# Post-norm recurrent block: the last block taken out of the loop and sent through the feed-forward part in 96 and 32 tokens

## The edit

The loop on TensorE and VectorE ends one pair of blocks earlier, and the last block is written out behind it. In the last block nothing is prepared for a block 32 (no x part, no padding of x, no 33rd copy). The mix of the last block is made in two parts: rows 0 to 95 (steps 0 to 11) behind step 12, rows 96 to 127 in another bank behind the last tanh. First norm, turn, copy, gate, tanh, up and the products run for 96 tokens and then for 32; gate and tanh take the three hidden tiles of a part at once, and only the late hid is made tile by tile. VectorE puts the early moments ahead of block 30's gt, and the early x1 between that gt and hid; block 30's last norm comes in pieces, its y behind all of hid. The warming matmuls go from nine calls of 512 columns to one of 512 in step 15 and three of 384 ahead of the last residual.

```diff
+EARLY = 96
+LATE = BLK - EARLY
+TAIL_WARM = 3
...
-        last_gate = [pre[0], pre[1], gate_ps]
+        late_mix = pre[0][EARLY:BLK, 0:D]
+        late_x1T = pre[0][:, D:D + LATE]
+        late_gate, late_up = pre[1], mix_bank[0]
         last_down = warm_ps
-        last_up = [up_ps, mix_bank[0], mix_bank[1]]
...
-            copy_x(NBLK, 0)
-            for n in range(3):
-                pool.wait_ge(var_ready, n + 1)
-                nc.gpsimd.tensor_tensor(root[:, n:n + 1], var_eps[:, n:n + 1], minus_half[:],
+            for at, (n, a, b) in enumerate(((0, 0, EARLY), (0, EARLY, BLK), (1, 0, BLK), (2, 0, BLK))):
+                pool.wait_ge(var_ready, at + 1)
+                nc.gpsimd.tensor_tensor(root[a:b, n:n + 1], var_eps[a:b, n:n + 1], minus_half[a:b, :],
                                         ALU.pow).then_inc(root_ready, 1)
...
-            for j in range(HT):
-                gate_tanh(LAST, j, gate_ps=last_gate[j], tile=j)
+            act.wait_ge(gate_ready, LAST + 1)
+            nc.scalar.activation(th[:, :, 0:EARLY], gate_ps[:, 0:HT * BLK].rearrange(
+                "p (j n) -> p j n", j=HT)[:, :, 0:EARLY], TANH, scale=0.5).then_inc(th_ready, 1)
+            act.wait_ge(gate_ready, LAST + 2)
+            nc.scalar.activation(th[:, :, EARLY:BLK], late_gate[:, 0:HT * LATE].rearrange(
+                "p (j n) -> p j n", j=HT), TANH, scale=0.5).then_inc(th_ready, 1)
...
+            def mm_part(out, lhsT, rhs, tiles, start, stop):
+                for c in tiles:
+                    last = nc.tensor.matmul(out[c:c + COLS, :], lhsT[:, c:c + COLS], rhs,
+                                            start=start, stop=stop, skip_group_check=True)
+                return last
...
-            with nc.tensor.Fori(1, NBLK // 2) as j:
-                period(j * 2, 0)
+            period(2, 0)
+            with nc.tensor.Fori(1, NBLK // 2 - 1) as j:
                 period(j * 2 + 1, 1)
+                period(j * 2 + 2, 0)
+            for i in range(STEPS):
+                chain_step(LAST, i, 1)
...
+                if i == 12:
+                    mm_part(mix(1), h[:, 1, :], WoC_T[:], early_tiles, start=False,
+                            stop=True).then_inc(mix_ready, 1)
+                if i == 13:
+                    up(2)
+                if i == 14:
+                    residual(LAST - 1)
+                if i == 15:
+                    keep_warm(WARM)
             pe.wait_ge(h_ready, SEQ)
-            mix_h(1)
-            residual(LAST - 1)
+            mm_part(late_bank, h[:, 1, :], WoC_T[:], late_tiles, start=False,
+                    stop=True).then_inc(mix_ready, 1)
+            pe.wait_ge(x1_ready, LAST + 1)
+            mm(x1T(1)[:, 0:EARLY], x1[:, 1, :], ident[:, 0:EARLY], start=True,
+               stop=True).then_inc(x1T_ready, 1)
             for j in range(HT):
                 down(LAST - 1, j)
...
+            early(gate_ps, gate_w[0], 0)
+            early(gate_ps, gate_w[1], 1)
+            early(gate_ps, gate_w[2], 2).then_inc(gate_ready, 1)
+            early(up_ps, up_w[0], 0)
+            pe.wait_ge(x1_ready, LAST + 2)
+            mm(late_x1T, x1[:, 1, :], ident[:, EARLY:BLK], start=True, stop=True).then_inc(x1T_ready, 1)
+            early(up_ps, up_w[1], 1)
+            early(up_ps, up_w[2], 2).then_inc(up_ready, 1)
+            pe.wait_ge(x1T_copied, LAST + 2)
+            late(late_gate, gate_w[0], 0)
...
+            late(late_up, up_w[2], 2).then_inc(up_ready, 1)
             for _ in range(TAIL_WARM):
-                keep_warm(512)
-            turn_x1(LAST, 1)
-            keep_warm(512)
-            for j in range(HT):
-                gate(LAST, j, gate_ps=last_gate[j], each=True)
-            for j in range(HT):
-                up(j, up_ps=last_up[j], each=True)
+                keep_warm(384)
             mm(last_down[:, 0:D], x1_T[:], ident[:], start=True, stop=False)
...
             dve.wait_ge(mix_ready, LAST + 1)
+            last_moments(0, first, mix(1)[first, :])
+            centred = last_centre(0, first, mix(1)[first, :])
+            gated = gated_tiles(LAST - 1)
+            last_out(x1[first, 1, :], 0, 0, first, centred, x1_ready)
+            hidden_tiles(LAST - 1, gated)
+            dve.wait_ge(mix_ready, LAST + 2)
+            last_moments(0, late, late_mix)
+            dve.wait_ge(x1T_ready, LAST + 1)
+            nc.vector.tensor_copy(x1_T[:, 0:EARLY], x1T(1)[:, 0:EARLY]).then_inc(x1T_copied, 1)
+            centred = last_centre(0, late, late_mix)
+            last_out(x1[late, 1, :], 1, 0, late, centred, x1_ready)
             dve.wait_ge(down_ready, LAST)
+            last_moments(1, every, down_ps[:, 0:D])
+            dve.wait_ge(x1T_ready, LAST + 2)
+            nc.vector.tensor_copy(x1_T[:, EARLY:BLK], late_x1T).then_inc(x1T_copied, 1)
+            other = last_centre(1, every, down_ps[:, 0:D])
...
```

More of the change, by code:

```diff
@@ L38 @@
             (X_EARLY * BLK, SEQ * BATCH)]
-TAIL_WARM = 8
+EARLY = 96
+LATE = BLK - EARLY
+TAIL_WARM = 3
 WARM = 512
@@ L59, in sem @@
             return ctx.enter_context(nc.semaphore(name))
-        x_sb = sb("x_sb", [D, SEQ * BATCH + BLK])
+        x_sb = sb("x_sb", [D, SEQ * BATCH])
         wc = sb("wc", [D, 4 * D + 2])
@@ L203, in _ @@
             nc.gpsimd.memset(out_bias[:], 0.0).then_inc(consts_ready, 1)
-            nc.gpsimd.memset(x_sb[:, SEQ * BATCH:], 0.0).then_inc(consts_ready, 1)
             nc.gpsimd.memset(minus_half[:], -0.5).then_inc(consts_ready, 1)
-            pool.wait_ge(consts_ready, 6)
+            pool.wait_ge(consts_ready, 5)
             pool.wait_ge(aws_loaded, 32)
@@ L261, in chain_tanh, with gate_tanh @@
                                      z(k, i, parity), TANH).then_inc(h_ready, 1)
-            def gate_tanh(k, j, gate_ps=gate_ps, tile=0):
-                act.wait_ge(gate_ready, k + 1 + tile)
+            def gate_tanh(k, j):
+                act.wait_ge(gate_ready, k + 1)
                 nc.scalar.activation(th[:, j, :], gate_ps[:, j * BLK:(j + 1) * BLK], TANH,
@@ L333, in turn_x1, with gate @@
                    stop=True).then_inc(x1T_ready, 1)
-            def gate(k, j, gate_ps=gate_ps, each=False):
+            def gate(k, j):
                 pe.wait_ge(x1T_copied, k + 1)
@@ L338, in gate, with up @@
                           start=True, stop=True)
-                if each or j == HT - 1:
+                if j == HT - 1:
                     last.then_inc(gate_ready, 1)
-            def up(j, up_ps=up_ps, each=False):
+            def up(j):
                 last = mm(up_ps[:, j * BLK:(j + 1) * BLK], wgu[:, HIDDEN + j * D:HIDDEN + (j + 1) * D],
                           x1_T[:], start=True, stop=True)
-                if each or j == HT - 1:
+                if j == HT - 1:
                     last.then_inc(up_ready, 1)
@@ L351, in residual, with down @@
                 mm(down_ps[:, 0:D], x1_T[:], ident[:], start=True, stop=False)
-            def down(k, j, tile=0, down_ps=down_ps):
-                pe.wait_ge(hid_ready, k + 1 + tile)
+            def down(k, j):
+                pe.wait_ge(hid_ready, k + 1)
                 last = mm(down_ps[:, 0:D], hid[:, j, :], wd[:, j * D:(j + 1) * D],
@@ L451, in _ @@
             period(1, 1, down_job=False)
-            with nc.tensor.Fori(1, NBLK // 2) as j:
-                period(j * 2, 0)
+            period(2, 0)
+            with nc.tensor.Fori(1, NBLK // 2 - 1) as j:
                 period(j * 2 + 1, 1)
-            pe.wait_ge(h_ready, SEQ)
-            mix_h(1)
-            residual(LAST - 1)
+                period(j * 2 + 2, 0)
+            early_tiles, late_tiles = range(0, EARLY, COLS), range(EARLY, BLK, COLS)
+            late_bank = pre[0][:, 0:D]
@@ new lines, in _ @@
+            x_last = x_blk[:, 1, BATCH:BATCH + BLK]
+            for i in range(STEPS):
+                chain_step(LAST, i, 1)
+                if i == 0:
+                    mix_h(0)
+                if i == 1:
+                    residual(LAST - 2)
+                if 2 <= i < 2 + HT:
+                    down(LAST - 2, i - 2)
+                if i == 5:
+                    mm_part(mix(1), row0[:], out_bias[:], early_tiles, start=True, stop=False)
+                    mm_part(late_bank, row0[:], out_bias[:], late_tiles, start=True, stop=False)
+                if i == 6:
+                    turn_x1(LAST - 1, 0)
+                if i == 7:
+                    mm_part(mix(1), x_last, mix_x_T[:], early_tiles, start=False, stop=False)
+                    mm_part(late_bank, x_last, mix_x_T[:], late_tiles, start=False, stop=False)
+                if i == 8:
+                    gate(LAST - 1, 0)
+                    gate(LAST - 1, 1)
+                if i == 9:
+                    gate(LAST - 1, 2)
+                if i in (10, 11):
+                    up(i - 10)
+                if i == 12:
[7 more added lines that the diff above has]
+                    keep_warm(WARM)
@@ L464, in _, with early, late @@
-            keep_warm(512)
```

(99 more changed lines are left out.)

## What the kernel has to compute

```python
def step(state, inp):                      # 512 steps, batch 8, state 128
    u_t, sp_t = inp
    state = jnp.tanh(state @ A.T + u_t @ B.T) + sp_t
    return state, state @ C.T
# u = x @ Wi.T + bi, sp = x @ Ws.T + bs, attn = ys @ Wo.T + bo
x = layernorm(x + attn)
gate, up = x @ wg.T, x @ wu.T              # int weights / 127, hidden 384
x = layernorm(x + (silu(gate) * up) @ wd.T)
```

## The kernel as it stood

| | |
|---|---|
| median of 3 runs | 297.13 us (296.85 to 298.14) |
| the profiled execution: its own time | 295.82 us |
| its span in the trace | 294.1 us |
| PE (matmul) busy | 263.5 us (90%) |
| VectorE (DVE) busy | 188.0 us (64%) |
| ScalarE (ACT) busy | 108.9 us (37%) |
| GpSimd (POOL) busy | 13.6 us (5%) |
| chain that ended last | PE 59%, ACT 28%, issue 11%, DVE 1% |

### Profiler output for the unedited kernel

How to read it: one execution, slowest core, us unless ns; L and a number is a source line. 1 busy time by engine, 2 the same in 40 slices (tenths; PEclk the granted TensorE clock), 3 DMA queues, 4 the chain that set the end, 5 groups by cost and what they waited for, 6 DMA issues and landing times.

```text
span 294.1 us, 20919 instructions
## 1 busy us (share of the span) xinstructions
PE 263.5 (90%) x8654; PEld 127.7 (43%) x8654; DVE 188.0 (64%) x857; ACT 108.9 (37%) x610; POOL 13.6 (5%) x48
## 2 busy tenths in 40 slices
PE   7899999999999999999999999999999999999994
PEld 4344444444444444444444444444444444444452
DVE  1346767667666667666667666766766666766664
ACT  3333333334333434333434333433333333333320
POOL 3000000000000000000000000000000000000001
PEclk9999999999999999999999999999999999999999
DMA  4300060000000000000000000000000000000000
GB/s 104 105 4 6 14 223 9 10 9 0 9 9 9 9 9 9 0 9 9 9 9 9 0 9 9 9 9 9 1 8 9 9 9 9 9 0 9 9 11 20
DMA packets 6063, 5.37 MB, mean 18 GB/s; under 512 B 673, under 2 KB 5666, under 8 KB 5922
## 3 DMA queue, kind: packets, MB, share of 16 engines
q1 hardware_dynamic: 5762, 5.05, 5.5%
q10 hardware_dynamic: 288, 0.13, 0.2%
HBM read 3.08 MB, written 2.10 MB: 18 GB/s over the span
## 4 chain that ended last, share of the span: by engine, by line
PE 59%; ACT 28%; issue 11%; DVE 1%; POOL 0%; POOLq 0%; DVEq 0%
ACT h L260 28%; PE pre_odd L292 26%; PE pre_even L292 25%; PE gate_ps L292 5%; PE down_ps L292 2%; PE warm_ps L292 1%; POOL root L245 0%; POOLq L51 0%; PE mix_odd L292 0%; DVE var_eps L656 0%; DVE stats L495 0%; DVE prev_x_T L601 0%; DVE mv L501 0%; DVE y L666 0%; DVE x L666 0%
## 5 line engine op out<-in xcount | busy, mean ns | idle before, releaser
L260 ACT ACTIVATE h<-pre_odd 128x8 f32<-128x8 f32 x260 | 46.2, 178 | 87.5 <-PE pre_odd L292 87.5
L292 PE MATMUL pre_odd<-h,wc 128*32 128x8 f32 x2080 | 64.6, 186 | 13.0
L260 ACT ACTIVATE h<-pre_even 128x8 f32<-128x8 f32 x251 | 44.6, 178 | 84.8 <-PE pre_even L292 84.8
L292 PEld LDWEIGHTS pre_odd<-h,wc 128*32 128x32 f32 x2080 | 40.9, 108 | 80.0 <-ACT h L260 78.1
L292 PE MATMUL pre_even<-h,wc 128*32 128x8 f32 x2008 | 62.4, 186 | 12.1
L292 PEld LDWEIGHTS pre_even<-h,wc 128*32 128x32 f32 x2008 | 39.5, 108 | 77.1 <-ACT h L260 75.5
L292 PE MATMUL up_ps<-x_T,wgu 128*32 128x128 f32 x752 | 38.1, 274 | 0.0
L292 PE MATMUL down_ps<-wd,hid 128*32 128x128 f32 x744 | 37.3, 274 | 0.0
L292 PE MATMUL gate_ps<-x_T,wgu 128*32 128x128 f32 x752 | 29.8, 274 | 0.0
L569 DVE SCALAR_TENSOR_TENSOR gt<-th,gate_ps 128x384 f32<-128x384 f32 x31 | 17.2, 555 | 18.3 <-ACT th L265 18.3
L265 ACT ACTIVATE th<-gate_ps 128x128 f32<-128x128 f32 x94 | 25.5, 272 | 0.0
(11 more groups left out here) (116 smaller groups left out, 264.7 us busy)
## 6 DMA issues: line engine op xcount, KB each, us to landing
out<-y SPq DMA_DIRECT2D x32, 64.0 KB, 1.6
x_sb<-x_t SPq DMA_DIRECT2D x1, 1536.0 KB, 6.4
x_sb<-x_t SPq DMA_DIRECT2D x1, 384.0 KB, 4.4
wgu_int<-w_gate_up SPq DMA_DIRECT2D x1, 384.0 KB, 4.2
wd_int<-w_down SPq DMA_DIRECT2D x1, 192.0 KB, 5.0
wc<-w_chain SPq DMA_DIRECT2D x1, 128.0 KB, 2.5
wo<-w_out SPq DMA_DIRECT2D x1, 128.0 KB
wc<-w_chain ACTq DMA_DIRECT2D x1, 65.0 KB, 2.6
```

What stands on the lines that cost most here:

```text
L260: nc.scalar.activation(h[:, parity, i * BATCH:(i + 1) * BATCH], z(k, i, parity), TANH).then_inc(h_ready, 1)
L292: last = nc.tensor.matmul(out[c:c + COLS, :], lhsT[:, c:c + COLS], rhs, start=start, stop=stop, skip_group_check=True)
```

## On the chip

The kernel now needs 0.52% more time.

The changed kernel takes 298.72 us (median of 20 runs, 297.55 to 300.09), the kernel before 297.1 us in its own 20 runs: ratio 1.0052, 95% interval 1.0038 to 1.0066, so about 1.6 us slower. The profiled execution took 298.64 us, with a span of 296.9 us.

What follows compares the result with a forecast made beforehand. The prediction took matmul and tanh to bound the recurrence, and dependent small operations the 10.2 us behind it. Savings of 0.4 and 0.3 summed to about 0.7 us, giving 296.5 us, range 295.7 to 297.7.

Steps and rivals of the forecast that it cites:

- Up to the last tanh nothing changes: Recurrence up to its last tanh at 283.93 us: nothing changes, since other jobs only fill gaps between matmul and tanh.
- The tail: The 10.2 us behind the last tanh, a chain of dependent small operations: predicted about 0.7 us shorter.
- The late copy of x_T: Behind the last tanh: x_T's late copy predicted at about 287.2 us, 0.4 us earlier.
- the last hid: Behind x_T's late copy: last hid predicted at about 289.0 us, taking 1.8 us instead of 2.15.
- the down products: Down matmuls behind the last hid: predicted to keep 0.6 us.
- The strongest way to slower: In the tail: fewer warming matmuls and waits halve the clock, 2.2 us of matmuls double, 298.6 us; any slowdown 0.11.

## Afterwards

### Why the prediction was wrong

**The main cause.** The change made the kernel 1.6 us slower because of something outside the stretch that the prediction looked at. Taking the last block out of TensorE's loop was done by pairing the blocks anew: block 2 ahead of the loop, then 3 and 4, and so on. So the first pass through the loop body, when its code is fetched, moved from blocks 2 and 3 to blocks 3 and 4, and a piece of code then had to come while the 1.5 MB load of x filled the DMA engines. It moved at 44.6 us; with only the load issued later it moved at 41.6 us. TensorE stood still from 45.4 to 47.2 us, the recurrence lost 1.9 us at one step, and the clock granted behind the gap was 0.62 from 47.2 to 49.0 us and 0.50 from 49.0 to 51.0, which cost the steps of that block another 0.3 us. The changed kernel took 298.72 us where the kernel before took 297.1. In a later job, in which the kernel before took 297.46, the changed kernel took 295.29 us with the peeled block put behind the loop (1.3 us of that difference lie in block 0, see the last section) and 296.43 with only the load issued later; the kernel before took 299.25 with only TensorE's loop reshaped and 299.54 with only its load issued earlier.

**The sum.** Between the two traces: 1.9 for the gap, 0.3 for the clock, less 0.7 for the tail, gives 1.5 us, and the medians differ by 1.6. The traces also differ by 1.2 us ahead of all this, in block 0, which the medians do not show: the profiled execution of the kernel before took 295.82 us, 1.3 us less than its median. See the last section.

**"Up to the last tanh nothing changes": the step that failed.** The prediction took the steps of the recurrence as bound by matmul and tanh, with all else in the gaps. That is true of a step whose code is there. It looked at which jobs each step holds, and not at where in memory the code of block 4 lies and when it is first read. The kernel before had its last piece at 36.4 us and its big load issued at 37.97 us, 1.6 us apart; both numbers were in its trace.

The Trainium skill ("Runtime: NRT & Kernel Launch", Instruction fetch mechanics) says that a sequencer fetches its code in 16 KiB blocks by a DMA queue of its own while it executes, and that this cost is mostly hidden. The trace agrees on the blocks (14 packets, 0.23 MB) and, for the pieces that moved between 11 and 38 us, on the hiding (no step of the recurrence there is longer than 0.6 us); over a bulk load the measurement decides, and it is 1.9 us for one block. By the same section a taken branch to a target that is not in the current window of two pages forces a fetch and a stall. The trace shows no such stall at the loop's branches back: from about 52 to 275 us TensorE's queue has no code packet, and no step of the recurrence is longer than 0.6 us.

**The tail: right in sum.** 0.7 us less was predicted behind the last tanh, and 0.70 was measured. The late copy of x_T was put 0.4 us earlier relative to the last tanh, it came 0.47 earlier. From there to the last hid 1.8 us was expected and 1.69 measured. One term was mis-sized: the down products were taken as unchanged at 0.6 us, and from the last hid to the statistics it is 0.79 us, against 0.57 before, so 0.2 us of the gain was given back. Before, the first of the three down products started at 289.20 us, 0.54 us ahead of the end of the last hid; now the three late hid are one run of 0.38 us, and the first down product starts at 292.17 us, 0.14 us ahead of its end. The down products, before and after:

```profile
289.20 1.04 PE L292 MATMUL warm_ps<-wd,hid 128*32 128x128 f32 x24
...
292.17 0.86 PE L300 MATMUL warm_ps<-wd,hid 128*32 128x128 f32 x24 [0.15 <-DVE hid L786]
```

In the kernel with the peeled block behind the loop, where nothing disturbs the rest, the span is 293.4 us against 294.1 before: the tail's 0.7 us alone.

**The strongest way to slower: the right time by the wrong cause.** It named 298.6 us by a clock that falls in the tail for want of warming matmuls. The tail held its clock: in the changed kernel, window by window, 1.00 up to 292 us. The clock did fall, but 240 us earlier and as a consequence of the gap, and it carried only 0.3 of the loss. A time that fits is no evidence for the mechanism beside it.

### What to carry to other kernels

Code has an arrival time like data. When a loop is peeled or re-paired, find in the trace when each engine's code packets move and what bulk transfers are in flight then, in the first pass through the loop above all; peel from the end if the front is busy, or issue the bulk load when the engine's code is complete. A gap inside a run of matmuls that share one wait, put down to "issue", right behind a bulk DMA, is the mark of it.

A change to the tail should be judged by two numbers, how long the tail is from the last instruction that both kernels share, and when that instruction comes. Here, in the profiled executions, the first got better by 0.70 us and the second worse by 3.5, of which 1.2 lie in block 0, and only the first belonged to the idea of the change.

### What the runs showed of the hardware that was not expected

- The arrival of a late piece of code is not the end of the wait: TensorE resumed 2.2 to 2.6 us after the packet moved (44.6 to 47.19 in the changed kernel, 44.6 to 46.97 with the loop reshaped alone, 36.6 to 39.02 with the early load, each packet time to 0.2 us). In all three the packet moved 5.4 to 5.8 us after the issue of the load of x, though in two different blocks, and the load was slow too: 7.9, 7.9 and 8.0 us from issue to landing, against 6.4 in the kernel before. With the load issued later the changed kernel, equally far along, had the piece 3.0 us earlier. That speaks for a packet that waits behind the load's transfers, but no trace shows when it was asked for, nor what fills the 2.2 to 2.6 us behind it.
- A gap of about 2 us on TensorE was followed by 1.2 GHz, although matmuls ran back to back in it from 47.2 us on (2.00 us busy of 2.00 at a granted clock of 0.50). "TensorE: Matmul & The Clock Gate" of the Trainium skill (Part 1) describes a gate that passes either half or all of the pulses; the windows at 0.50 and 1.00 agree, and 0.62 is a window that holds both.
- Block 0 has a smaller gap of the same look, while x and the feed-forward weights load, in code that is the same in all kernels. It stands in the traces of the changed kernel, of the late load, of the reshaped loop and of the early load, but not in those of the kernel before and of the kernel with the peeled block behind the loop. In the changed kernel:

```profile
10.65 0.39 PE L300 MATMUL warm_ps<-warm 128*32 128x512 bf16 x1 [0.85 <-issue]
```

The piece of code moved at 8.2 us there, again 2.4 us before TensorE resumed, and at 6.2 us in the kernel before. The kernel with the early load has it although its TensorE program is that of the kernel before, so it does not need the change; there it is 1.25 us long, and the granted clock from 13 to 15 us is 0.50. The kernel before spreads over spans from 294.4 to 296.8 us in the job of the experiments, and that with the peeled block behind the loop lies at 293.4 to 293.7 in four of five runs, which is why its median is lower than the sum of the shown parts. In 5 of the 23 runs of the kernel before the mean granted clock was 0.992 to 0.994, with spans of 295.9 to 296.8 us, against 0.999 or 1.0 in the others; its profiled execution, with neither gap nor fallen clock, has 294.1 us. That the gap of block 0 comes in most executions of the kernel before is likely, but no trace shows it, and how often it comes in each kernel stays open.
